# Planning the work beside a recurrence step by step, with separate PSUM banks and a reordered end

## What was changed

- The plan is made by simulating each step of 1.48 us and letting each engine take, in named time windows of the step, the first task of a list whose inputs are ready. TensorE gets 0.58 us of fill a step, VectorE two windows (between the sum and the subtraction, and behind the subtraction), ScalarE one behind the step's three activations. Before, TensorE's pieces were laid out one after another at 0.53 us a step and the others' work was hung on fixed distances behind them; VectorE had both recurrence operations in a row, ahead of its other items.
- The shared expert's up parts get two PSUM banks of their own, its down part one, the input product and router one, and the tiles' up and down parts one each. The waits that served shared banks go.
- Tiles a unit: 2 in units 5 to 24, 3 in units 25 to 31, and 4 in the unit without steps. By the same formula 13 tiles are left for the end, where 16 were.
- At the end, a tile's list entries and rows are gathered three tiles ahead instead of two, and PE's order in a round is up of the next tile, transposes of the one behind it, down of this one. Up and down alternate between two banks each.
- The splitting of weights (88 pieces) is spread over steps up to 302 instead of up to about 166.
- The program loop has a body of 6 units and runs twice, with 21 units written out; before it was a body of 2 units that ran 12 times.

The diff, cut to its core:

```diff
-    SLOTS = [2 if n >= NE else 0 for n in range(NU)]
+    LOOP = 6
+    RING = 6
+
+    SLOTS = [0 if n < NE else 2 if n <= 4 * LOOP else 3 for n in range(NU)] + [4]
+    FIRST = [sum(SLOTS[:n]) for n in range(NU + 2)]
 
     def tiles_for(left):
         return (left + E * (P - 1)) // P
 
 
     AT_END = left_after(SLOTS) + 2 * P
-    for _ in range(2):
+    for _ in range(SLOTS[NU]):
         AT_END -= min(P, -(-(AT_END) // E))
     FLUSH = tiles_for(AT_END + 2 * P)
-    TILES = 2 * (NU - NE) + 2 + FLUSH
+    TILES = FIRST[NU + 1] + FLUSH
...
-        ub = [bank(f"ub{i}") for i in range(2)]
-        db = [bank(f"db{i}") for i in range(2)]
+        sub = [bank(f"shared_up{i}") for i in range(2)]
+        sdb = bank("shared_down")
+        xb = bank("input_and_routes")
+        tub = bank("tile_up")
+        tdb = bank("tile_in_and_down")
...
+        GATE_LINKS, OH_LINK, RANK_LINK, PICK_LINKS = 28, 12, 24, 11
+        STEP = 1.48
+        FILL = 0.58
...
-                put(tiles, ("T", 0), KC, 0.15)
-                put(has_s, "ROWS", KC, 0.15, 2)
-                put(has_s, "LOG", 14, 0.03, 3)
-                put(tiles, ("U", 0), JC * KC * 3, 0.057, 4)
-                ups(0, 4), ups(1)
-                put(tiles, ("D", 0), JC * 3, 0.218)
-                downs(0), ups(2), downs(1)
-                put(has_x, "XT", KC, 0.15, 5)
-                ups(3), downs(2)
-                put(has_s, "RANK", 2, 0.06, 18)
-                put(tiles, ("T", 1), KC, 0.15)
-                ups(4), downs(3)
-                put(has_x, "XW", JC * KC * 3, 0.057, 12)
-                ups(5), downs(4), ups(6), downs(5), ups(7), downs(6)
-                put(tiles, ("U", 1), JC * KC * 3, 0.057)
-                downs(7)
-                put(tiles, ("D", 1), JC * 3, 0.218)
...
+                tasks = []
+
+                def task(on, name, us, *needs, count=1, earliest=0.0):
+                    tasks.append([on, name, us, [x for x in needs if x is not None], count, earliest, 0])
+
+                for k in range(tiles):
+                    task("pe", ("T", k), 0.16, ("y", k - 1) if k else None, count=KC, earliest=-1.0 if k < 2 else 8.0)
+                    task("act", ("xg hi", k), 0.6, ("T", k))
+                    task("dve", ("xg lo", k), 0.69, ("xg hi", k))
+                    task("pe", ("U", k), 0.0565, ("xg lo", k), count=JC * KC * 3)
+                    task("act", ("gelu", k), 0.6, ("U", k))
+                    task("act", ("hidt hi", k), 0.6, ("gelu", k))
+                    task("dve", ("hidt lo", k), 0.69, ("hidt hi", k))
+                    task("pe", ("D", k), 0.216, ("hidt lo", k), count=JC * 3)
+                    task("dve", ("y", k), 0.75, ("D", k))
...
+                if has_x:
+                    task("pe", ("XT", 0), 0.16, ("gate", RANK_LINK + 1) if has_s else None, count=KC, earliest=8.0)
+                    task("act", ("xt", 0), 0.6, ("XT", 0))
+                    task("act", ("xp hi", 0), 0.6, ("xt", 0))
+                    task("dve", ("xp lo", 0), 0.69, ("xp hi", 0))
+                    task("pe", ("XW", 0), 0.0565, ("xp lo", 0), count=JC * KC * 3)
+                    for i in range(JC):
+                        task("act", ("xw", i), 0.29, ("XW", 0))
+                if has_s:
+                    for j in range(JS):
+                        task("pe", ("SD", j), 0.216, ("hid lo", j), ("acc", 0), count=3)
+                    for j in range(JS):
+                        task("pe", ("SU", j), 0.0565, ("x1 lo", 0), ("silu", j - 2) if j >= 2 else None, count=2 * KC * 3)
+                        task("act", ("tanh", j), 0.29, ("SU", j))
+                        task("dve", ("silu", j), 0.62, ("tanh", j), ("hid lo", j - 2) if j >= 2 else None)
+                        task("act", ("hid hi", j), 0.3, ("silu", j))
+                        task("dve", ("hid lo", j), 0.3, ("hid hi", j))
+                    task("dve", ("add", 0), 0.75, ("SD", JS - 1))
...
+                def fits(x, on, t, limit):
+                    return x[0] == on and x[4] > x[6] and x[5] <= t and all(n in end and end[n] + 0.05 <= t for n in x[3])\
+                        and t + x[2] <= limit
+
+                def run(on, t, limit, place):
+
+                    busy = t
+                    while t < limit:
+                        x = next((x for x in tasks if fits(x, on, t, limit)), None)
+                        if x is None:
+                            t += 0.05
+                            continue
+                        if on == "pe":
+                            if not place or place[-1][0] != x[1]:
+                                place.append((x[1], x[6], x[6]))
+                            place[-1] = (x[1], place[-1][1], x[6] + 1)
+                        else:
+                            place.append(x[1])
+                        x[6] += 1
+                        t = busy = t + x[2]
+                        if x[6] == x[4]:
+                            end[x[1]] = t
+                    return busy
+
+                s = 0
+                while any(x[6] < x[4] for x in tasks):
+                    b, i = s * STEP, min(s, U - 1)
+                    for x in tasks:
+                        if x[0] == "pool" and not x[6] and all(n in end and end[n] <= b for n in x[3]):
+                            x[6], end[x[1]] = 1, b + x[2]
+                    run("pe", b - 0.18, b - 0.18 + FILL, self.pe[i])
+                    t = run("dve", b + 0.21, b + 0.72, self.dve[i][0])
+                    run("act", b + (1.3 if s in prep else 0.66), b + 1.75, self.act[i])
+                    run("dve", max(t, b + 0.62) + 0.2, b + (0.9 if s - 1 in prep else 1.6), self.dve[i][1])
+                    s += 1
+                    assert s < 999, [x for x in tasks if x[6] < x[4]]
+                self.length = s
...
-            return 1 + 3 * i // 2 if i < 2 * SHARED_JOBS else 40 + 2 * (i - 2 * SHARED_JOBS)
+            return 1 + 2 * i if i < 2 * SHARED_JOBS else 2 + 4 * (i - SHARED_JOBS)
...
-            for n in range(6):
+            for n in range(2 * LOOP):
                 sp_unit(sp, Num(n), plan_of(n), True, n > 0, prep=True)
-            with sp.Fori(3, NU // 2 - 1) as q:
-                for c in range(2):
-                    sp_unit(sp, Num(c, q, 2), plan_of(6 + c), True, True)
-            for n in range(NU - 2, NU + 1):
-                sp_unit(sp, Num(n), plan_of(n), n < NU, False)
+            with sp.Fori(2, 4) as q:
+                for c in range(LOOP):
+                    sp_unit(sp, Num(c, q, LOOP), plan_of(2 * LOOP + c), True, True)
+            for n in range(4 * LOOP, NU):
+                sp_unit(sp, Num(n), plan_of(n), True, n + 2 < NU)
+            sp_unit(sp, Num(NU), plan_of(NU, 2), False, False)
...
-        def pool_unit(pool, n, has_s, tiles, pick):
-            m, t = n - 1, (n - NE) * 2
-            if tiles and (t.above(0)):
-                pool_y(pool, t - 1)
-            if has_s:
-                pool_pow(pool, m)
-            if tiles:
-                pool_base(pool, t, n - 1)
-                pool_y(pool, t)
-                pool_base(pool, t + 1, n - 1)
-            if has_s:
-                pool_entries(pool, m)
-            if pick:
-                for a in range(2):
-                    pool_tile_in(pool, t + (2 + a), n)
...
+            t = Num(FIRST[NU + 1])
+            pool_tile_entries(pool, t + 2, Num(NU))
+            pool_tile_rows(pool, t + 2, Num(NU))
             for f in range(FLUSH):
                 pool_base(pool, t + f, Num(NU))
-                if f + 2 < FLUSH:
-                    pool_tile_in(pool, t + (f + 2), Num(NU))
+                if f + 3 < FLUSH:
+                    pool_tile_entries(pool, t + (f + 3), Num(NU))
+                    pool_tile_rows(pool, t + (f + 3), Num(NU))
                 pool_y(pool, t + f)
...
-                    if j == 0:
-                        pe.wait_ge(nlog_ready, (m + 1).v())
-                    elif j == 1:
-                        if tile is not None:
-                            pe.wait_ge(eg_done, (tile + 1).v())
-                        elif m.above(0):
-                            pe.wait_ge(g_done, (m * JS).v())
-                    elif j == 6:
-                        if pl.x:
-                            pe.wait_ge(xw_ready, ((m + 3) * KC).v())
-                        else:
-                            pe.wait_ge(rank_used, (m + 1).v())
-                    else:
-                        pe.wait_ge(g_done, (m * JS + {2: 1, 3: 2, 4: 4, 5: 5, 7: 6}[j]).v())
+                    pe.wait_ge(x1p_ready, (m + 1).v())
+                    if m.above(0) or j >= 2:
+                        pe.wait_ge(g_done, (m * JS + (j - 1)).v())
...
-                        t = t0 + k
-                        if lo == 0:
-                            if k == 1 and pl.x:
-                                pe.wait_ge(xp_hi, (n + 2).v())
-                            elif t.above(0):
-                                pe.wait_ge(y_ready, t.v())
```

(169 more changed lines are left out.)

350 lines of the change are left out of this document (142 added, 208 removed).

## What the kernel has to compute

```python
# x: (2, 2048, 512), h0: (2, 512)
def _L0_cond_ref(x, h0, Wx, Wh, b):            # the recurrence, 2048 steps
    xw = jnp.einsum('ntd,dh->nth', x, Wx) + b
    def step(prev_h, xw_t):
        next_h = jnp.tanh(xw_t + prev_h @ Wh)
        return (next_h, next_h)
    _, hs = jax.lax.scan(step, h0, jnp.swapaxes(xw, 0, 1))
    return jnp.swapaxes(hs, 0, 1)

def _L1_cond_ref(x, t_emb, router_W, router_bias, w1, w3, w2, W1e, W2e):
    shared = jax.nn.silu(xf @ w1) * (xf @ w3) @ w2          # 1024 hidden
    s = jax.nn.sigmoid(jnp.concatenate([xf, tf], axis=-1) @ router_W)
    _, topk_idx = jax.lax.top_k(s + router_bias, 2)         # 2 of 8 experts
    ...                                                     # gates, combine
    h = jax.nn.gelu(jnp.einsum('nc,ech->enh', xf, W1e), approximate=False)
    y = jnp.einsum('enh,ehc->enc', h, W2e)
    routed = jnp.einsum('ne,enc->nc', combine, y)
    return (shared + routed) / 3

x = x + _L0_cond_ref(x, cond_1024, Wx, Wh, b)
x = x + _L1_cond_ref(x, cond_1024, ...)
```

## The kernel as it stood

| what | value |
|---|---|
| median of the timed runs | 3802.41 us |
| the profiled execution's own time | 3817.59 us |
| its span in the profile | 3815.8 us |
| busy share: PE, weight load, VectorE, ScalarE, GpSimd | 83%, 68%, 38%, 31%, 11% |
| chain that ended last, by engine | PE 65%, VectorE 13%, issue 9%, ScalarE 8%, DMA 4% |
| mean granted TensorE clock | 0.892 of full speed |
| recurrence matmuls L700 and L706, busy | 1174.2 us and 1143.4 us |
| shared up L794, x6144 | 478.5 us |
| expert tiles, up L842 x3456 and down L853 x864 | 304.8 us and 269.6 us |

### Profiler output for the unedited kernel

The page is one execution under the profiler, slowest core; times in us unless marked ns, Lnnn a source line. Parts: engine busy times, 40 slices in busy tenths (PEclk is TensorE's granted clock), DMA queues, the critical chain, the costliest instruction groups (busy, mean ns, idle before and its releaser), DMA issues.

```text
span 3815.8 us, 189314 instructions
## 1 busy us (share of the span) xinstructions
PE 3160.5 (83%) x79368; PEld 2594.0 (68%) x79368; DVE 1446.1 (38%) x7030; ACT 1170.3 (31%) x7258; POOL 422.9 (11%) x419
## 2 busy tenths in 40 slices
PE   5677889998989898989989898989899899973344
PEld 5566777777777777777777777777777777762222
DVE  3443334444444343444444343444344444441111
ACT  4343333333333333333333333333333333320000
POOL 0000001111101111101111011111111111111111
PEclk6777889998999999999999999999999999986666
DMA  6743223333233223333333232233333332330000
GB/s 231 259 138 81 75 78 89 93 90 87 81 87 87 86 77 88 89 90 92 91 86 85 81 87 86 76 88 89 90 91 92 92 84 76 99 101 28 25 4 1
DMA packets 137983, 338.37 MB, mean 89 GB/s; under 512 B 24317, under 2 KB 24317, under 8 KB 137088
## 3 DMA queue, kind: packets, MB, share of 16 engines
q1 hardware_dynamic: 115456, 275.09, 25.0%
q0 software_dynamic: 21632, 50.51, 4.3%
HBM read 272.75 MB, written 59.06 MB: 87 GB/s over the span
## 4 chain that ended last, share of the span: by engine, by line
PE 65%; DVE 13%; issue 9%; ACT 8%; DMA 4%; DVEq 0%; POOL 0%; SPq 0%; POOLq 0%; ACTq 0%
PE zb L700 25%; PE zb L706 19%; PE ub L794 6%; PE ub L842 6%; ACT hp L946 5%; DVE pre L1114 5%; PE db L853 4%; PE db L807 2%; PE ub L735 2%; DVE we L1299 1%; ACT hist L947 1%; DMA out<-tile_room,mb 1%; DMA mb<-expert_lists,first 1%; DMA tile_room<-x_rows_all,mb 1%; ACT we L1065 1%
## 5 line engine op out<-in xcount | busy, mean ns | idle before, releaser
L700 PEld LDWEIGHTS zb<-hp,wh 128*128 128x128 f16 x32768 | 982.0, 97 | 786.6 <-ACT hp L946 696.9
L700 PE MATMUL zb<-hp,wh 128*128 128x32 f16 x32768 | 1174.2, 179 | 337.4 <-ACT hp L946 239.8
L706 PE MATMUL zb<-hp,wh 128*128 128x32 f16 x32768 | 1143.4, 178 | 29.4 <-issue 28.4
L946 ACT ACTIVATE hp<-pre 128x8 f16<-128x8 f32 x2048 | 427.0, 208 | 2205.5 <-DVE pre L1114 2205.4
L706 PEld LDWEIGHTS zb<-hp,wh 128*128 128x128 f16 x32768 | 974.3, 97 | 32.4 <-issue 31.2
L1114 DVE TENSOR_REDUCE pre<-zb 128x8 f32<-128x24 f32 x2048 | 370.7, 181 | 952.0 <-PE zb L706 932.6
L1118 DVE TENSOR_TENSOR hp<-hist,hp 128x8 f16<-128x8 f32 x2048 | 342.9, 167 | 927.2 <-ACT hist L947 926.7
L794 PE MATMUL ub<-x1p,stream 128*128 128x128 f16 x6144 | 478.5, 220 | 5.8 <-DMA stream<-shared_up_parts 3.6
L947 ACT ACTIVATE hist<-pre 128x8 f32<-128x8 f32 x2048 | 408.8, 200 | 0.0
L794 PEld LDWEIGHTS ub<-x1p,stream 128*128 128x128 f16 x6144 | 363.4, 98 | 18.3 <-issue 7.7
L957 ACT ACTIVATE zb<-xw 128x8 f32<-128x8 f32 x2048 | 341.2, 167 | 0.0
(11 more groups left out here) (123 smaller groups left out, 1847.8 us busy)
## 6 DMA issues: line engine op xcount, KB each, us to landing
stream<-shared_up_parts SPq DMA_DIRECT2D x256, 512.0 KB
stream<-shared_down_parts SPq DMA_DIRECT2D x256, 256.0 KB, 3.4
xn<-in_x SPq DMA_DIRECT2D x64, 128.0 KB, 4.1
x_rows_all<-tile_room SPq DMA_DIRECT2D x4, 2048.0 KB, 10.0
tile_room<-in_L_cond_W1e SPq DMA_DIRECT2D x16, 512.0 KB, 5.2
out<-tile_room SPq DMA_DIRECT2D x4, 2048.0 KB, 9.4
x_rows_all<-acc SPq DMA_DIRECT2D x64, 128.0 KB
tile_room<-in_L_cond_W2e SPq DMA_DIRECT2D x16, 512.0 KB, 3.8
```

What stands on the lines that cost most here:

```text
L700: nc.tensor.matmul(zs[:, j, 0:REP * B], wpart(wh, 1, k, j * P, P), hp[:, k:k + 1, 0, :, 0].to_broadcast([P, REP, B]), start=(j == 0 and k ...
L706: mm = nc.tensor.matmul(zs[:, j, B:B + REP * B], wpart(wh, 0, k, j * P, P), hp[:, k:k + 1, :, :, 0].to_broadcast([P, REP // 2, 2, B]), sta ...
L946: nc.scalar.activation(hp[:, :, 0, :, :], pre[:, :, :, :], ACT.Tanh, scale=1.0 / WS).then_inc(h_hi, 1)
```

## Timing with the edit

Faster: a run takes 9.5% less time than it did.

| | before | after |
|---|---|---|
| median of the timed runs | 3801.05 us | 3438.68 us (3433.62 to 3444.87) |
| span of the profiled execution | 3815.8 us | 3431.8 us |
| first sum of the recurrence to the last | 3352.5 us | 3198.2 us |
| last sum to the end | 442.4 us | 213.8 us |

The ratio to the kernel before is 0.9048 (95% interval 0.9028 to 0.9068). Between the two profiled executions lie 384 us, between the medians 362 us: the profiled execution of the kernel before took 3817.59 us, 16 us more than its median, that of the changed kernel 5 us less. The starts of the 2048 sums on VectorE (L1114 before, L1154 after) say where they went: 1 us ahead of the first sum, 34 us in units 0 to 4, 135 us in units 5 to 24 and 229 us behind the last sum are saved, and units 25 to 31 became 15 us longer.

The account below looks back on a forecast made before the run. The prediction took stalls in the step chain through TensorE, VectorE and ScalarE, plus the end, to bound the kernel. 22 + 2048 x 1.53 = 3155 us, plus 218 us of end, gave 3373, say 3375 us; range 3290 to 3520 us.

Parts of the forecast that it names:

- The end: After the last step: 13 tiles at 11 us, unit without steps about 65 us, last write 10 us; 218 us instead of 440.
- The steps: All 2048 recurrence steps: fewer stalls bring the mean from 1.64 us to about 1.53 us, not to 1.47.
- shared banks: In the recurrence steps: one of three named sources of stalls that the change acts on; no size of its own.
- long VectorE items ahead of a sum: In the recurrence steps: VectorE work named as a source of stalls that the change acts on; no separate size.
- tile work waiting on its own chain: In the recurrence steps: tile work named as a source of stalls that the change acts on; no separate size.
- The term that was mis-sized: Units with three tiles: slightly more TensorE work than 64 slots of 0.58 us, so a few us behind their last step.
- The early units: Units 0 to 4: no term of their own, counted within 2048 steps at 1.53 us each.
- The other side: Rival in the steps: misfitting static slots stall every step, three-tile units overflow; 1.78 us a step, 3885 us; slower 0.04.

## Review

### Why the prediction was right

The change makes the kernel 9.5% faster, 3801 to 3439 us. The main cause is the end, behind the last of the 2048 steps: it fell from 442 to 214 us, 229 of the 384 us between the two traces. There a tile took 27.25 us and now takes 10.2 us. Putting the old end back into the changed kernel (rows gathered two tiles ahead and the engines' old order) brought a tile back to 27.2 us, the end to 379 us and the span from 3431.8 to 3593.2 us. So these two edits are worth 165 us of the end. The other 64 us come with 13 tiles left instead of 16 and are not shown apart from the longer unit ahead of them.

Point by point, against a forecast of 3375 us (3290 to 3520 us):

- **The end.** It was put at 218 us: 13 tiles at 11 us, 65 us for the unit without steps, 10 us for the last write. It took 214 us: about 10.2 us a tile and 129 us for the 13, 65.5 us for the unit, and 18 us behind them, so that two small misses cancel. The reason given was that the line of write, fetch and gather stands ahead of the transposes and the down part, and would run beside them once rows are gathered three ahead. That is what the runs show, with one addition: the new order of the engines gives the last 3.2 us. With only the gather two ahead put back a tile took about 19 us, with only the old order 13.4 us, with both 27.2 us. With the old order VectorE picks a tile ahead of the operation the down part waits for, and TensorE idles 4.5 us. A part of the 17 us a tile is clock: TensorE is busy 10.6 us a tile in the kernel before (granted clock 0.63) and 7.8 us in the changed one (0.83), for the same matmuls. That the clock rose because the idle time went is likely, but not shown apart.
- **The steps.** The forecast was a mean of 1.53 us a step where all of them had taken 1.64. In units 5 to 24 it is 1.53 us (1955 us for 1280 steps). The number is right, but in part by luck: of the three losses that the forecast named (shared banks, long VectorE items ahead of a sum, tile work waiting on its own chain) the runs show the second, as part of what the layout gives, and about half of the 135 us saved there comes from two things it did not name. Of these 1280 steps 265 took over 1.6 us before and 124 do now; their excess over 1.48 us fell from 176 to 42 us. The layout by windows is worth 62 us of the 135: with the old layout put back, and two tiles a unit, units 5 to 24 took 2020 instead of 1958 us.
- **What the forecast of the steps left out.** The loop: each jump back stalls TensorE for about 4 us, and 9 jumps in these units became 1, about 34 us; the kernel before with a body of six units instead of two, and nothing else, was 1.2% faster (ratio 0.9853 to 0.9903). The rest of the 135 us is about 39 us, and some 30 us of it are pauses of TensorE in the middle of a unit: in step 36 or 37 it stood still for 1.0 to 2.6 us in 19 of these 20 units, 32 us in all, with nothing in the profile to wait for; in the changed kernel two pauses of 1 us are left. They were nearly gone with the old layout in the changed kernel too (3.5 us left), and not with the loop of six alone (25 us left), so another part of the change has a share in it. The separate PSUM banks, the ring of six instead of four entries for the tiles' lists and the place of the input transposes are among what is left to choose from; none was run alone. So it is not shown that the shared banks cost anything.
- **The term that was mis-sized.** The forecast said that units with three tiles hold slightly more work than their 64 slots, so that "a few us pile up behind their last step", and kept 1.53 us a step for them. They take 1.64 us: six units end in a step of 9 to 13 us, because the overflow is not only TensorE's time but a chain of a late weight load (3.62 us), an up part, ScalarE, VectorE and a down part. With two tiles in these units they took 680.7 instead of 735.9 us, the end grew by 14 us, and the kernel became faster still, ratio 0.8889 against 0.9048. So this part of the change costs about 35 us by the spans, and 60 us by the ratios, which were taken on different chips.
- **The early units.** They too were counted at 1.53 us. Units 0 to 4 take 508.8 us, 1.59 us a step (543.0 us before; 522.1 us with the old layout put back). With 22 + 2048 x 1.53 = 3155 us forecast and the last step over at about 3219 us, the three-tile units (about 50 us over) and these (about 19 us over) explain the 64 us by which the forecast was low.
- **The other side.** The rival was that every step stalls on a misplaced task, at 1.78 us a step. No unit came near it: the slowest unit's mean is 1.70 us, with three tiles.

The granted clock is not the cause of the shorter steps. Window of units 5 to 24 of the kernel before:

```profile
563.90:2653.60 2089.70, 1893.20 (x49280) 1562.65 (x49279) 845.90 (x4260) 687.38 (x4460) 240.93 (x219) 0.95 0.31 87
```

The clock is 0.95 here and 0.99 after, and TensorE is busy 1893 us instead of 1870 us for the same number of matmuls, so at most 23 of the 135 us are faster matmuls.

### What to carry to other kernels

Where an engine serves a recurrence and fills its gaps with other work, look at which long operations stand in a row ahead of the next link: here order alone was worth 62 us in 1280 steps. A plan is worth checking at its overflow, since what does not fit is paid as a whole chain of waits and not as busy time. At an end made of indirect fetches, ask of each gather behind which write it is issued: gathering three tiles ahead took a tile from 27.2 to 13.4 us by itself, the new order alone to 19.1 us, and both to 10.2 us. Count the jumps back of a program loop, and read the step behind each. Look also for pauses of an engine that waits for nothing, as at step 36 here: a forecast made from waits alone leaves them out.

### What the runs showed of the hardware

- A jump back of the loop stalled TensorE with nothing to wait for: 3.9 to 4.5 us at each of the 11 jumps of the kernel before (steps of 5.4 to 6.0 us), 3.7 us at the one of the kernel after (a step of 4.71 us), 3.0 to 3.4 us at the three of the loop of six. At the same place in written-out code that pause is missing. VectorE stands still too: in the kernel before its next instruction starts 3.2 to 3.9 us behind its branch. The Trainium skill, "Advanced Engine Details and Errata", section Control Flow Timing, has about 51 ns for a branch that is always taken and about 108 ns for a compare-and-branch. The trace of the kernel before has the compare-and-branch at 45 ns on ScalarE, 63 ns on VectorE, and 79 ns on TensorE where the jump is not taken, but 4.4 to 5.1 us on TensorE where it is taken; there the trace does not agree, and the measurement decides. What the 4 us consist of, no run here shows.
- In the kernel before TensorE also paused for 1.0 to 2.6 us inside written-out code, in step 36 or 37 of each of the units 6 to 24, with no wait in the profile. What these pauses consist of, no run here shows either.
- In the new end the granted clock changes inside each round. Windows of the kernel after over the later part of one up part and over the down part behind it:

```profile
3365.00:3368.20 3.20, 3.20 (x35) 3.20 (x33) 0.97 (x6) 0.00 (x0) 0.69 (x1) 0.55 0.03 5
3368.50:3371.20 2.70, 2.70 (x14) 1.10 (x12) 0.00 (x0) 0.36 (x1) 1.75 (x2) 1.00 0.01 0
```

  TensorE had stood idle for 2.3 us and started the up part at 1.00 (2.4 GHz). The clock was 0.50 (1.2 GHz) from 3364.5 to 3367.9 us and 1.00 again for the down part. The 48 up matmuls take 4.81 us in this way, 3.99 us where all of them run at 1.00 (the run with the old order put back), and 5.05 us where nearly all run at 0.50 (the run with the whole old end). The down part takes 2.66 us at 1.00 and 5.29 us at 0.50. The up matmuls start 107 ns apart at 0.50; at 1.00 the closest follow each other at 56 ns, and others wait longer, 83 ns in the mean. The Trainium skill, "TensorE: Matmul & The Clock Gate", section What you observe, has gaps of about 107 ns for slow and 56 ns for fast matmuls of this shape; the trace agrees on both.
